# Attention with layer norm on one core: another order of the start-up and of the last tiles

### What is the reference?

```python
q, k, v = proj(wq, bq), proj(wk, bk), proj(wv, bv)              # x_seq @ w + b, per head, d_k = 64
scores = jnp.einsum('bhqd,bhkd->bhqk', q, k) / jnp.sqrt(jnp.float32(d_k))
scores = scores + spatial_bias[:, 0][dist][None, None]          # dist = |dh| + |dw| on the 30 x 30 grid
attn = jax.nn.softmax(scores, axis=-1)
ctx = jnp.einsum('bhqk,bhkd->bhqd', attn, v)
out = ctx.transpose(0, 2, 1, 3).reshape(B, S, d_model) @ wo + bo
resid = out + x_seq
out = (resid - mu) * jax.lax.rsqrt(var + 1e-5) * ln_gamma + ln_beta
```

### What does the change do?

In the prologue the first 128 columns of wk and wq are loaded by themselves and the rest later, on two issuing queues (SyncE and ScalarE); the raw weights, the split halves and the first value tiles lie in other buffers; the order of splits, copies and evictions is another. The bias window was loaded from a DRAM copy bias_by_w, itself made by a DRAM to DRAM transfer from bias_grid. Now four transfers load for each of 120 partitions one contiguous stretch of bias_grid into chunk, and GpSimd copies it mirrored into window. At the end the final tiles come one or more units earlier; their split into high and low part goes from GpSimd to ScalarE and VectorE, and the bias is added to their residual earlier. The order within the images between is as it was. Lines that only declare or rename semaphores, and some context, are left out.

```diff
-FINAL_UNITS = [56, 56, 60, 60, 62, 62, 64, 64]
+FINAL_UNITS = [54, 54, 58, 58, 60, 60, 62, 62]
+FINAL_EVICT = [57, 57, 61, 61, 63, 63, 65, 66]
 
 
 def pv_parts(u, last=False):
...
-        items += [("final", t) for t in range(NT) if FINAL_UNITS[t] + 1 == u]
+        items += [("final", t) for t in range(NT) if FINAL_EVICT[t] == u]
...
 
-        raw_wk, raw_wq = weight_view(prob_flat, 0), weight_view(prob_flat, KT * D)
-        raw_wv, raw_wo = weight_view(turned_flat, 0), weight_view(turned_flat, KT * D)
-        wk_split, wq_split = wv_sb, wo_sb
+        raw_wk, raw_wq = weight_view(turned_flat, 0), weight_view(turned_flat, KT * D)
+        raw_wv, raw_wo = weight_view(prob_flat, 0), weight_view(value_flat, 0)
+        chunk = prob_flat[:, KT * D:KT * D + WIN * BIAS]
+        wk_split = wo_sb[:, :, :, 0:D - 128]
+        wq_split = ctx_flat[:, KT * TT:KT * TT + 2 * KT * (D - 128)].bitcast(F32R).rearrange(
+            "p (a k n) -> p a k n", a=2, k=KT)
         bv_wide = ctx_flat[:, 0:KT * TT].rearrange("p (k t) -> p k t", k=KT)
...
+        def staged(im, t):
+            n = value_rows(t)[2]
+            return turned_flat[0:n, t * D:t * D + D] if im is pro else stage[0:n, t % 2, :]
...
+            def by_rows(w):
+                return w.rearrange("(t p) n -> p t n", p=128)
...
                          allow_slow_non_contiguous=True).then_inc(line_in, 16)
+            sp.dma_start(raw_wk[:, :, 0:128], by_rows(wk)[:, :, 0:128]).then_inc(wk0_raw, 16)
             for t in range(NT):
                 sp.dma_start(first_x(t)[0:rows(t), :], x_t[0, t * TT:t * TT + rows(t), :]).then_inc(first_x_in[t], 16)
-            sp.dma_start(raw_wq, wq.rearrange("(t p) n -> p t n", p=128)).then_inc(wq_raw, 16)
             for dst, src in ((bk_col, bk), (bq_col, bq), (bv_col, bv)):
...
-            sp.dma_start(raw_wv, wv.rearrange("(t p) n -> p t n", p=128)).then_inc(wv_raw, 16)
-            sp.dma_start(raw_wo, wo.rearrange("(t p) n -> p t n", p=128)).then_inc(wo_raw, 16)
             sp.wait_ge(grid_made, 5)
             sp.dma_start(bias_grid, grid).then_inc(grid_kept, 16)
-            def keep_split(kind, src, kept, split):
-                sp.wait_ge(w_lo, split)
-                for part in range(2):
-                    for p in range(PAIRS):
-                        sp.dma_start(w_split[p, :, kind, part, :, :], src[:, part, :, 128 * p:128 * p + 128].bitcast(F32)
-                                     ).then_inc(kept, 16)
-            keep_split(KEY, wk_split, wk_kept, 3)
+            sp.wait_ge(chunk_cleared, 1)
             sp.wait_ge(grid_kept, 16)
-            windows = bass.AP(tensor=bias_grid.tensor, offset=bias_grid.offset + GRID - 1,
-                              ap=[[BIAS, BIAS + 2], [-1, GRID], [1, GRID]])
-            sp.dma_start(bias_by_w.rearrange("w h v -> h w v"), windows, allow_slow_non_contiguous=True).then_inc(by_w_kept, 16)
-            keep_split(QUERY, wq_split, wq_kept, 4)
-            sp.wait_ge(by_w_kept, 16)
-            sp.wait_ge(cleared, 1)
             for a in range(2):
                 for r in range(2):
                     row, r0 = 2 * QUAD * a + QUAD * r, 3 + HALF // GRID * r - a
-                    sp.dma_start(window[row:row + GRID, :, :], bias_by_w[:, r0:r0 + WIN, :]).then_inc(window_in, 16)
+                    lines = bass.AP(tensor=bias_grid.tensor, offset=bias_grid.offset + r0 * BIAS,
+                                    ap=[[1, GRID], [1, (WIN - 1) * BIAS + GRID]])
+                    sp.dma_start(chunk[row:row + GRID, 0:(WIN - 1) * BIAS + GRID], lines).then_inc(chunk_in, 16)
             sp.wait_ge(pad_cleared, 1)
             for b in range(2):
                 for r in range(2):
                     sp.dma_start(v_dram[b, r, HALF:SK, :], stage[0:SK - HALF, 0, :]).then_inc(v_padded, 16)
-            for dst, src in ((bo_all, bo), (gamma_all, gamma), (beta_all, beta)):
-                sp.dma_start(dst[:, :], src.rearrange("(a d) -> a d", a=1).broadcast_to([TT, D])
-                             ).then_inc(small_in, 16)
...
+            def keep_split(kind, first, rest, src, kept):
+                sp.wait_ge(lo_done[first], 1)
+                for part in range(2):
+                    sp.dma_start(w_split[0, :, kind, part, :, :], w_sb[:, kind, part, :, :].bitcast(F32)).then_inc(kept, 16)
+                sp.wait_ge(lo_done[rest], 1)
+                for p in range(1, PAIRS):
+                    for part in range(2):
+                        sp.dma_start(w_split[p, :, kind, part, :, :],
+                                     src[:, part, :, 128 * p - 128:128 * p].bitcast(F32)).then_inc(kept, 16)
+            keep_split(KEY, "wk0", "wk", wk_split, wk_kept)
+            sp.dma_start(raw_wo, by_rows(wo)).then_inc(wo_raw, 16)
...
+                    if u == -5:
+                        for dst, src in ((bo_all, bo), (gamma_all, gamma), (beta_all, beta)):
+                            sp.dma_start(dst[:, :], src.rearrange("(a d) -> a d", a=1).broadcast_to([TT, D])
+                                         ).then_inc(small_in, 16)
+                        keep_split(QUERY, "wq0", "wq", wq_split, wq_kept)
...
-                for work in im.out_tiles(u - 4):
+                for work in im.out_tiles(u - 4) + im.finals(u - 2):
...
-                elif u == XT_UNITS[0]:
+                elif u == XT_UNITS[0] + 2:
...
+                    if work[0] == "final":
+                        pe.wait_ge(final_lo, t + 1)
+                    else:
+                        pe.wait_ge(split_lo, out_no(im, work) + 1)
...
-            pe.wait_ge(cleared, 3)
+            pe.wait_ge(q_cleared, 1)
...
+            def next_weights(kind, p):
+                act.dma_start(w_sb[:, kind, :, :, :].bitcast(F32), w_split[(p + 1) % PAIRS, :, kind]
...
-                if half and not (im.last and p == PAIRS - 1):
-                    if im is pro:
-                        act.wait_ge((wk_kept, wq_kept)[kind], 16 * 2 * PAIRS)
-                    act.dma_start(w_sb[:, kind, :, :, :].bitcast(F32), w_split[(p + 1) % PAIRS, :, kind]
-                                  ).then_inc(w_in[kind], 16)
+                if half and not (im is pro and p == PAIRS) and not (im.last and p == PAIRS - 1):
+                    next_weights(kind, p)
...
-                if im is pro and t < 2:
-                    act.wait_ge(v_padded, 64)
-                else:
+                if im is pro and t == 0:
+                    act.wait_ge(lo_done["wq"], 1)
+                elif im is not pro:
+                    if im.b == 0 and t == 0:
+                        act.wait_ge(v_padded, 64)
...
-                nc.scalar.activation(stage[0:n, t % 2, :], r_ps[0:n, bank, :], ACT.Copy).then_inc(bank_free[bank], 1)
+                nc.scalar.activation(staged(im, t), r_ps[0:n, bank, :], ACT.Copy).then_inc(bank_free[bank], 1)
...
+            def final_split(im, t):
+                m = rows(t)
+                act.wait_ge(ctx_kept, GROUPS * im.b + GROUPS - PAIR_GROUPS + t // 2 + 1)
+                use = ("final", t - 2) if t >= 2 else ("out", NT - 2 + t)
+                act.wait_ge(bank_full[bank_of(use)], im.use(use) + 1)
+                nc.scalar.activation(ctx_split[:, t % 2, 0, :, 0:m], ctx_sb[:, :, t * TT:t * TT + m], ACT.Copy
+                                     ).then_inc(final_hi, 1)
+            q_scale = -float(DK) ** -0.5
+            act.dma_start(raw_wq[:, :, 0:128], by_rows(wq)[:, :, 0:128]).then_inc(wq0_raw, 16)
+            act.wait_ge(wk0_raw, 16)
+            weight_hi("wk0", w_sb[:, KEY, 0, :, :], raw_wk[:, :, 0:128])
+            for t in range(2):
+                xt_hi(pro, t)
+            act.wait_ge(wq0_raw, 16)
+            weight_hi("wq0", w_sb[:, QUERY, 0, :, :], raw_wq[:, :, 0:128], q_scale)
+            act.dma_start(raw_wv, by_rows(wv)).then_inc(wv_raw, 16)
+            for t in range(2, 5):
+                xt_hi(pro, t)
+            act.dma_start(raw_wk[:, :, 128:D], by_rows(wk)[:, :, 128:D]).then_inc(wk_raw, 16)
+            for t in range(5, NT):
+                xt_hi(pro, t)
+            act.dma_start(raw_wq[:, :, 128:D], by_rows(wq)[:, :, 128:D]).then_inc(wq_raw, 16)
+            act.wait_ge(wv_raw, 16)
+            weight_hi("wv", wv_sb[:, 0, :, :], raw_wv)
+            act.wait_ge(columns_in, 48)
+            keep_piece(pro, 4, 0)
             act.wait_ge(wk_raw, 16)
-            weight_hi(w_sb[:, KEY, 0, :, :], raw_wk[:, :, 0:128])
+            weight_hi("wk", wk_split[:, 0], raw_wk[:, :, 128:D])
+            keep_piece(pro, 4, 1)
             act.wait_ge(wq_raw, 16)
-            weight_hi(w_sb[:, QUERY, 0, :, :], raw_wq[:, :, 0:128], -float(DK) ** -0.5)
-            for t in range(NT):
-                xt_hi(pro, t)
-            weight_hi(wk_split[:, 0], raw_wk)
-            weight_hi(wq_split[:, 0], raw_wq, -float(DK) ** -0.5)
-            act.wait_ge(columns_in, 48)
+            weight_hi("wq", wq_split[:, 0], raw_wq[:, :, 128:D], q_scale)
             act.wait_ge(bq_scaled, 1)
```

(139 more changed lines are left out.)

11 lines of the change are left out of this document (3 added, 8 removed).

### Where does the old version spend its time?

The page is one execution under the profiler, slowest core; times in us unless marked ns, Lnnn a source line. Parts: engine busy times, 40 slices in busy tenths (PEclk is TensorE's granted clock), DMA queues, the critical chain, the costliest instruction groups (busy, mean ns, idle before and its releaser), DMA issues. The chain is left out here.

```text
span 3299.0 us, 127110 instructions
## 1 busy us (share of the span) xinstructions
PE 3141.2 (95%) x52744; PEld 2127.7 (64%) x52744; DVE 2608.9 (79%) x5589; ACT 2758.5 (84%) x7015; POOL 1413.7 (43%) x3049
## 2 busy tenths in 40 slices
PE   2899999999999999999999999999999999999986
PEld 2566666666666666666666666666666666666654
DVE  2477978878797887979778797887979778797887
ACT  1698897988889898898988889898898988889784
POOL 0133536354262533526344262543526344262545
PEclk7999999999999999999999999999999999999999
DMA  5222322323223232322323223232322323223221
GB/s 159 62 78 72 96 72 73 99 61 96 83 78 90 68 95 70 95 71 73 99 60 95 83 79 90 66 93 73 96 70 74 99 60 96 84 78 90 66 74 27
DMA packets 317939, 267.44 MB, mean 81 GB/s; under 512 B 109913, under 2 KB 240985, under 8 KB 317361
## 3 DMA queue, kind: packets, MB, share of 16 engines
q1 hardware_dynamic: 172242, 130.32, 15.2%
q10 hardware_dynamic: 145120, 129.00, 13.3%
HBM read 193.73 MB, written 63.66 MB: 78 GB/s over the span
## 5 line engine op out<-in xcount | busy, mean ns | idle before, releaser
L939 DVE CUSTOM_DVE_ANT_0 prob<-s_ps,window 128x450 f32<-128x450 f32 x1920 | 1108.3, 613 | 458.9 <-PE s_ps L693 458.8
L809 ACT ACTIVATE prob<-prob,own 128x450 f32<-128x450 f32 x1920 | 1266.2, 663 | 161.0 <-DVE own L939 151.0
L825 ACT ACTIVATE prob<-prob,weight 128x450 f32<-128x450 f32 x1920 | 1173.3, 660 | 75.0 <-POOL weight L1052 75.0
L952 DVE STREAM_TRANSPOSE prob_t<-prob 128x960 f32<-128x960 f32 x960 | 1125.5, 1173 | 57.4 <-PE pv_ps L713 34.5
L713 PEld LDWEIGHTS pv_ps<-prob_t,values 64*64 64x64 f32 x30720 | 752.5, 133 | 379.3 <-issue 335.8
L693 PE MATMUL s_ps<-k_sb,q_sb 64*32 64x450 f32 x15360 | 845.9, 544 | 43.8 <-DVE own L939 42.1
L713 PE MATMUL pv_ps<-prob_t,values 64*64 64x120 f32 x30720 | 856.2, 260 | 26.3 <-ACT ctx_sb L835 24.2
L610 PE MATMUL r_ps<-xt,w_sb 128*128 128x450 f32 x3072 | 705.8, 377 | 9.0 <-ACT stage L783 3.9
L610 PEld LDWEIGHTS r_ps<-xt,w_sb 128*128 128x128 f32 x3072 | 562.1, 189 | 94.7 <-issue 29.4
L1038 POOL TENSOR_TENSOR lead<-own,other 128x4 f32<-128x4 f32 x480 | 112.1, 233 | 1017.2 <-DMA other<-own 1016.8
L1052 POOL TENSOR_TENSOR weight<-total,minus_one 128x4 f32<-128x4 f32 x480 | 503.0, 1048 | 37.7
(11 more groups left out here) (56 smaller groups left out, 1462.7 us busy)
## 6 DMA issues: line engine op xcount, KB each, us to landing
w_sb<-w_split ACTq DMA_DIRECT2D x126, 512.0 KB, 4.0
values<-v_dram ACTq DMA_DIRECT2D x256, 240.0 KB, 3.2
tokens<-in_x SPq DMA_DIRECT2D x214, 240.0 KB, 3.2
other<-own SPq DMA_DIRECT2D x1920, 1.0 KB, 2.2
out<-tokens SPq DMA_DIRECT2D x105, 240.0 KB, 2.7
v_dram<-stage SPq DMA_DIRECT2D x96, 240.0 KB, 2.8
v_dram<-stage SPq DMA_DIRECT2D x32, 180.0 KB, 2.4
tokens<-in_x SPq DMA_DIRECT2D x30, 120.0 KB, 3.4
```

The lines of the kernel that those rows point to most:

```text
L809: nc.scalar.activation(prob[:, im.unit(u) % RING, head, 0:HALF], prob[:, im.unit(u) % RING, head, 0:HALF], ACT.Exp, scale=-1.0, bias=own[: ...
L825: nc.scalar.activation(prob[:, im.unit(u) % RING, head, 0:HALF], prob[:, im.unit(u) % RING, head, 0:HALF], ACT.Copy, scale=weight[:, s, c: ...
L939: nc.vector.tensor_tensor_reduce(prob[:, im.unit(u) % RING, head, 0:HALF], s_ps[:, u % 2, head, 0:HALF], window[:, w0:w0 + HALF // GRID, : ...
L952: nc.vector.transpose(out=prob_t[:, g % 2, v % PER_GROUP, :, :].rearrange("p h k -> p (h k)"), in_=prob[:, im.unit(u) % RING, :, :].rearra ...
```

### What were the times without the change?

| what | value |
| --- | --- |
| time, median of 3 | 3302.53 us |
| the profiled execution's own time | 3300.92 us |
| its span | 3299.0 us |
| PE (TensorE matmul) busy | 3141.2 us, 95% |
| ACT (ScalarE) busy | 2758.5 us, 84% |
| DVE (VectorE) busy | 2608.9 us, 79% |
| POOL (GpSimd) busy | 1413.7 us, 43% |
| idle of PE in r_ps matmuls of line 628 (values) | 41.9 us |
| granted TensorE clock, mean | 0.989 |

### What happened to the run time?

The kernel now needs 1.5% less time.

| what | before | after |
| --- | --- | --- |
| time, median of 4 | 3304.12 us | 3251.72 us (3249.26 to 3253.44) |
| ratio of the times, 95% interval | | 0.9847 (0.9835 to 0.9858) |
| span of the profiled execution | 3299.0 us | 3251.1 us |
| first biased scores | 80.3 us | 32.6 us |
| from the first biased score of the last unit to the end | 54.9 us | 54.7 us |

The change saves 52.4 us in the medians, 47.9 us in the two spans; the profiled execution of the kernel before was 3.2 us shorter than its median. The last two rows are starts of VectorE's operation that adds the bias window: the first starts 80.27 - 32.58 = 47.7 us earlier, and from the last unit's (3244.14 before, 3196.44 after) to the end of the span both kernels need the same. All of the gain is at the start; the new end gave none.

The account below looks back on a forecast made before the run. The prediction took the start to be bound by DMA and the order of issues, and the end by GpSimd's chain. It summed 3302.5 - 47 + 3 - 12 = 3246 us, range 3234 to 3262.

Parts of the forecast that it names:

- The term that failed: End of the kernel: moving splits and bias adds off GpSimd was to save net 12 us.
- 47 us of gain: Start: without the DRAM copy, first biased scores were to come at about 33 us in place of 80.3.
- the 8 us by which the projections came earlier: Start: transposes no longer wait for all of wk and wq, so projections start some 8 us earlier, about 18 us.
- the second wait: Start: the wv split, through its buffer, and so the value tiles queue behind the slow copy; no separate size.
- the slow stretch: Start: copying the bias grid in short runs holds DMA to 8 to 14 GB/s for about seven 3.25 us slices.
- its way to a slower kernel: Start: whole-line loads run at 8 GB/s, 1.2 MB take 150 us, kernel about 3380 us; slower given 0.03.
- A third step of the start: Prologue after the first biased scores: the wq split queues in front of exchanges, perhaps giving back 2 or 3 us.
- two stretches of GpSimd on the chain: End: splits and bias adds before the last totals, 6.65 us, and the last two tiles' split wait, 8.75; both mostly go.

### Why was the prediction right at the start and wrong at the end?

The prediction said 3246 us with a range of 3234 to 3262; measured were 3251.7 us. The size is right, but of its two terms one held and the other failed. The term that failed, 12 us, is smaller than the range is wide: without it the forecast would have been 3258 us, in the range as well, so that the total could not tell whether the end had worked. As far as the end goes, the hit is luck.

The main cause of the gain is the start. The first biased scores came at 32.6 us in place of 80.3. The prediction said 33 us and 47 us of gain. Three waits stood there, and the runs priced each:

- The copy of the bias grid from DRAM to DRAM, 214.5 KB in runs of 120 bytes: it moved at 8 GB/s, and SyncE's issues behind it took 35.2 us. With the kernel before changed only so that the copy is issued over 45 and 16 lines instead of 61, it took 3275.3 us and its first biased scores came at 58.0 us, 22 us earlier. With the old copy put back into the kernel after, it took 3272.2 us and they came at 57.8 us, 25 us later. This is about half of the gain.
- The wv split waited until the split halves of wk and wq were written to DRAM. With that wait put back into the kernel after, and the writes of wq's halves moved up behind those of wk, ScalarE waited 13.6 us for the writes and the first biased scores came 16.8 us later; the kernel took 3267.5 us.
- The transposes of the first image waited for the weights and for the bias columns. The prediction put the 8 us by which the projections came earlier down to the weights loaded in front. That is not enough: with the copy already in two and the first columns loaded in front, the projections still started at 27.5 us, because VectorE's scaling of bq waited for the bias columns and stood ahead of everything. With the scaling put back in front in the kernel after, the first biased scores came 4.6 us later.

25.3 + 16.8 + 4.6 = 46.7 us, of 47.7. That the parts nearly make up the whole fits waits that stand one behind the other, but no run put two of them back together.

The prediction gave wv's place in SBUF as the reason for the second wait. In the trace of the kernel before that place, the home of wk's halves alone, came free early: ScalarE waited for wk's halves and had issued the next load of wk's columns by 38.8 us. The wait that ended last was for the halves of wq, which lay elsewhere. It stood in ScalarE's list in front of the wv split, for the next load of wq's columns:

```profile
75.68 0.34 ACTq L770 DMA_DIRECT2D w_sb<-w_split  x1
...
76.12 1.91 ACT L747 ACTIVATE wv_sb<-prob_t 128x2048 fp32r<-128x2048 f32 x1 [36.12 <-DMA w_split<-wo_sb]
```

So it was the order of ScalarE's list that held wv up to 76 us, and the change also moves these loads behind the wv split. A run with the order alone changed was not made.

The prediction read the slow stretch as a price of short runs, and its way to a slower kernel was that loads of whole lines could be as slow. The run with the copy in two parts says otherwise: the runs were as short, and the stretch at 8 GB/s was gone. The slow copy kept the DMA engines busy for only a tenth; the four loads of whole lines, over 30 rows each, landed 5.0 us (median) after their issue. The Trainium skill, page "DMA: Bandwidth & Descriptors", section "Why a DMA increments its semaphore by 16 and not by 1", says that the number of engines of a DMA is the largest one up to 16 that divides the slowest dimension of both sides. By it 61 lines give one engine, 45 give 15 and 16 give 16. The two traces agree with that, though their views do not count engines: 8 GB/s at a busy share of one tenth with 61 lines, and 55 GB/s and more at a share near 100%, other writes included, with 45 and 16.

A third step of the start was off in size: that writing wq's halves later, in front of the exchanges, would cost 2 to 3 us. It cost nothing. The first transpose of the probabilities of unit 0 started at 131.7 us before and at 81.8 us after, 49.9 us earlier, 2 us more than at the first biased scores.

The end is the term that failed: 12 us net were forecast and none came. With the old end put back, the kernel after took 3248.2 us, ratio 0.9842 against 0.9847. From the first biased score of the last unit to the end of the span it was 54.9 us before, 54.7 us after, and 54.0 us with the old end put back. The prediction took two stretches of GpSimd on the chain, 6.65 and 8.75 us, and counted them as saved once GpSimd was relieved. But the length of a stretch on the chain is not what its removal gives. In the kernel before, TensorE was at work through most of both:

```profile
3254.02 5.85 PE L653 MATMUL r_ps<-wo_sb,ctx_split 128*120 128x512 f32 x24
3261.14 3.29 PE L713 MATMUL pv_ps<-prob_t,values 64*64 64x120 f32 x117 [1.27 <-ACT ctx_sb L835]
...
3270.14 10.32 PE L653 MATMUL r_ps<-wo_sb,ctx_split 128*120 128x512 f32 x44 [0.78 <-issue]
3283.80 7.37 PE L653 MATMUL r_ps<-wo_sb,ctx_split 128*120 128x512 f32 x24 [3.34 <-POOL ctx_split L1069]
```

At the first stretch it multiplied until 3259.87 us and then waited 1.27 us; at the second it multiplied until 3280.46 us and then waited 3.34 us for GpSimd's split. That is 4.6 us of waiting in place of 15.4. In the kernel after, TensorE waits 2.83 us in front of the second pair of tiles and 2.92 us in front of the last, both times for VectorE, which carries sums, statistics, norms, transposes and now half of the splits. Its idle time from the first biased score of the last unit to the end of its last product was 10.4 us before and 11.1 us after. The last normalisation came no sooner either, 17.3 us into the stretch in place of 16.8: the first two final tiles, two units earlier, now stood for 7.65 us of TensorE between the halves of a product with the values, and ScalarE's copy of that product stood in its list in front of the last normalisation. With these two tiles back at unit 56 the last normalisation came at 12.1 us, but the stretch, 52.6 us in one run, was hardly shorter than the 53.2 to 54.7 us of the kernels with the new end. What the prediction left out was to follow the new order on each of the other three engines.

### What carries over to other kernels?

A stretch of the DMA view at a few GB/s with a busy share of one tenth points at a transfer that few engines carry: look at the size of its outermost dimension, and cut it so that it divides (here 61 into 45 and 16) before you redesign the data's path. A wait taken from the chain is worth only the distance to the next wait, so walk every engine's list through the new order: at the start several waits had to go together (the weights in front gave nothing without the scaling moved as well), and at the end TensorE had waited only 4.6 us in GpSimd's 15.4. Before you count a stretch of the chain as saved, read how long the engine behind it was really idle. Small loads (2 KB of bias columns each) behind larger ones on a queue, and an instruction of 0.17 us that waits for them at the head of an engine's list, held VectorE up for 6.9 us in one run here and 7.8 us in another.

### What did the runs show of the hardware that was not expected?

A copy of 214.5 KB from DRAM to DRAM took some 27 to 31 us at 8 GB/s with 61 outer lines (27 by its size and rate, 31 between the issues around it with the copy put back). With 45 and 16 its two parts landed 7.8 and 8.3 us after their issues, with 2 MB of other writes behind them.

The stretch between start and end, with the same work in nearly the same order, is not equally long from kernel to kernel: from the first biased score to the end of the span it was 3218.7 us before, 3218.5 us after, 3215.9 us with the copy in two parts, 3212.1 us with the copy put back and 3221.4 us with the first columns in front. It moves by up to 9 us with no cause that these runs show, so the total time can't decide on a term of 2 or 3 us. The distance between two marks within a trace is steadier, but not exact either: at the end it varied by 2.3 us between kernels with the same end. The two extremes there had the old end and mean granted clocks of 0.93 (52.8 us) and 0.86 (55.1 us), so the clock is a likely cause of that scatter; it is not shown.

The product of two final tiles (24 matmuls) took 5.78 to 5.86 us at full clock and 7.1 to 7.8 us in a number of other places, and the traces show that the granted clock makes the difference. These are the first two, the next two and the last two tiles of the kernel after:

```profile
3204.20:3211.85 7.65, 7.65 (x28) 5.64 (x30) 3.63 (x4) 3.34 (x7) 1.86 (x5) 0.74 0.01 0
3220.17:3225.95 5.78, 5.78 (x28) 4.31 (x31) 4.44 (x6) 0.60 (x1) 0.00 (x0) 1.00 0.29 88
3237.14:3242.95 5.81, 5.80 (x24) 4.27 (x24) 5.64 (x10) 0.00 (x0) 2.11 (x4) 1.00 0.25 80
```

and this is the last product with the first two tiles back at unit 56:

```profile
3232.54:3239.80 7.26, 7.26 (x24) 5.28 (x24) 6.98 (x13) 0.00 (x0) 2.30 (x5) 0.78 0.38 121
```

Each line is a stretch: its length, then busy us of PE, PEld, DVE, ACT and POOL with their counts, the granted clock, the DMA's busy share and GB/s. The clock has two levels, 0.50 (1.2 GHz) and 1.00 (2.4 GHz); 0.74 and 0.78 are means of stretches at both. In the kernel after it was 0.50 from 3202 to 3208 us and 1.00 from 3209 us on; TensorE had been idle for 3.75 us up to 3200.50 us. The last product stood behind the same wait of 2.92 us in both kernels and ran at 1.00 in one and 0.78 in the other. So a wait in front of TensorE can cost more than its own length at the end of a kernel, and it does not do so every time.
